# Key and value projections of two attentions as three fp32r products, with the halves made by GpSimd

## What was changed

From the third batch on, the keys and values of the first and fourth attention are made from an upper half (a copy rounded to fp32r) and a lower half (what is left) of the context and of the weights: upper x upper, upper x lower and lower x upper, six fp32r matmuls per tile. GpSimd makes the halves, of the key and value weights once per attention and of the context once per batch from the third on. The lower half of the context overwrites the context in its buffer. The other pieces of the diff count semaphores.

```diff
+            if self.stack:
+                extras[1].append(("half", "k", 1))
+                extras[9].append(("half", "ctx", 2))
+                extras[12].append(("half", "v", 1))
+                for b in range(3, B):
+                    extras[(b - 2) * H + (9 if b % 2 else 3)].append(("half", "ctx", b))
...
+        ctxR = [within(at, f"context_halves{n}", [P, 2, ND, SKE], F32R) for n, at in enumerate((W2A_AT + 6048, CTX_AT))]
+        kvR = {kind: [within(at, f"{kind}_weight_halves{n}", [P, ND, D], F32R) for n, at in enumerate(ats)]
+               for kind, ats in (("k", (W2A_AT + 7552, ND * D)), ("v", (PT_AT, 2 * ND * D)))}
...
+        def halve_in_pool(pool, mark, n, upper, lower, of):
+
+            pool.tensor_copy(upper, of).then_inc(mark, 1)
+            pool.wait_ge(mark, n + 1)
+            pool.tensor_tensor(lower, of, upper.bitcast(F32), ALU.subtract).then_inc(mark, 1)
+
+        def halves_done(t, what, b):
+
+            return t.p0 + (2 if what == "k" else 6 if what == "v" else 4 if b == 2 else 2 + 2 * b)
+
+        def half_in(pool, t, what, b):
+
+            n = halves_done(t, what, b) - 2
+            if what == "ctx":
+                pool.wait_ge(t.ctx_landed[b % 2], landed_context(t, b))
+                raw, halves = ctxT[:, b % 2], [ctxR[n][:, b % 2] for n in range(2)]
+            else:
+                last = t.gen_index("k", 1, t.NO - 1) if what == "k" else t.gen_index("v", 1, NKT - 1)
+                pool.wait_ge(t.gen_ready, t.g0 + last + 1)
+                raw, halves = w_att(t.L, 1 if what == "k" else 2), [kvR[what][n][:, :, :] for n in range(2)]
+            halve_in_pool(pool, padded, n, halves[0], halves[1], raw)
...
+                elif t.stack and b >= 2 and kind in "kv":
+                    if o == 0:
+                        pe.wait_ge(padded, halves_done(t, kind if b == 2 and kind == "v" else "ctx", b))
+                    for c in range(ND):
+                        for wh, ch in ((0, 0), (0, 1), (1, 0)):
+                            flags = dict(start=(c + wh + ch == 0), stop=(c == ND - 1 and wh == 1))
+                            if kind == "k":
+                                m = pe.matmul(dst[:, 0:SKE], kvR["k"][wh][:, c, o * P:(o + 1) * P],
+                                              ctxR[ch][:, b % 2, c, :], **flags)
+                            else:
+                                m = pe.matmul(dst[0:KT + 1, 0:t.VW], ctxR[ch][:, b % 2, c, o * KT:(o + 1) * KT + 1],
+                                              kvR["v"][wh][:, c, :], **flags)
...
             for s in t.plan:
-                if s[0] == "in" and s[2] == t.NI - 2:
+                if s[0] == "half":
+                    half_in(pool, t, s[1], s[2])
+                elif s[0] == "in" and s[2] == t.NI - 2:
                     reciprocal_root_in(pool, t, s[1])
```

More of the change, by code:

```diff
@@ L157, in __init__ @@
             self.s0 = 16 * B if L else 0
+            self.p0 = 2 + (2 + 4 + 2 * (B - 2)) * (L > 0)
             self.stacked, self.stacked8 = sems[f"stacked{L}"], sems[f"stacked8{L}"]
@@ L420, in __init__ @@
         self.pooled, self.upper, self.lower = pooled, upper, lower
-        self.pooled0, self.upper0, self.lower0 = 4, 16 * B, 3 * B
+        self.pooled0, self.upper0, self.lower0 = 2 + 2 + 2 * (4 + 2 * (B - 2)), 16 * B, 3 * B
 MOE_SEMS = dict(
@@ L1435, in gen @@
                     if b == 0 and o == 0:
-                        act.wait_ge(padded, 3)
+                        act.wait_ge(padded, t.p0 - 1 if t.L else 2)
                     ins = act.activation(pad_of(b, o), src[0:KT, 0:D].rearrange("p (j e d) -> p j e d", e=2, d=16), ACT.Copy)
@@ L1456, in att_scalar @@
                         act.wait_ge(t.spilled[0], t.s0 + 16)
-                        act.wait_ge(padded, 4)
+                        act.wait_ge(padded, t.p0)
                         queries_stacked(act, t, 0, range(2, NSTACK))
@@ L1502, in stack_queries @@
                     if b == 0 and t.L:
-                        sp.wait_ge(padded, 4)
+                        sp.wait_ge(padded, t.p0)
                     elif b == 0:
@@ L2313, in halves_by_pool, with next_halves @@
             n = [0]
[L2315 to L2320, removed]
+            def next_halves(upper, lower, of):
+                halve_in_pool(pool, f.pooled, f.pooled0 + n[0], upper, lower, of)
+                n[0] += 2
             if t is not None:
@@ L2326, in halves_by_pool @@
                 freed(pool, t, t.gen_index("n", 3))
-                halve_in_pool(xR[:, 0, 0], xR[:, 0, 1], xnT[:, :, 0:TOK])
+                next_halves(xR[:, 0, 0], xR[:, 0, 1], xnT[:, :, 0:TOK])
                 of = raw_hidden_weights(f)[:, :, 0:POOL_UP * P]
-                halve_in_pool(w1R[0][:, 0], w1R[0][:, 1], of)
-                halve_in_pool(output_weights(0, 0), output_weights(0, 1), raw_output_weights(f)[:, 0, :])
+                next_halves(w1R[0][:, 0], w1R[0][:, 1], of)
+                next_halves(output_weights(0, 0), output_weights(0, 1), raw_output_weights(f)[:, 0, :])
                 return
@@ L2334, in halves_by_pool @@
             for tile in range(1, f.NF):
-                halve_in_pool(output_weights(tile, 0), output_weights(tile, 1), raw_output_weights(f)[:, tile, :])
+                next_halves(output_weights(tile, 0), output_weights(tile, 1), raw_output_weights(f)[:, tile, :])
         def shared_hidden_3(pe, f, s):
```

## The computation

```python
x = x + _L0_xattn_ref(_layernorm(x, axis=-1), ctx_1024, ctx_1024, L0_xattn_W_q, L0_xattn_b_q, L0_xattn_W_k, ...)
...
    qh = (q @ W_q.T + b_q).reshape(Bq, Sq, H, d_k).transpose(0, 2, 1, 3)
    kh = (k @ W_k.T + b_k).reshape(Bq, Sk, H, d_k).transpose(0, 2, 1, 3)
    vh = (v @ W_v.T + b_v).reshape(Bq, Sk, H, d_k).transpose(0, 2, 1, 3)
    scores = jnp.einsum('bhqd,bhkd->bhqk', qh, kh) / math.sqrt(d_k)
    scores = jnp.where(mask == 0, jnp.float32(-jnp.inf), scores)
    attn = jax.nn.softmax(scores, axis=-1)
    context = jnp.einsum('bhqk,bhkd->bhqd', attn, vh)
...
x = x + _L3_xattn_ref(_layernorm(x, axis=-1), ctx_1024, ctx_1024, mask_SxS2_bk0, L3_xattn_Wq, L3_xattn_Wk, ...)
```

## Where the time went without the edit

| | us |
|---|---|
| median of 3 runs | 2339.78 (2339.69 to 2347.0) |
| the profiled execution | 2337.95 |
| its span | 2336.1 |
| TensorE busy | 2202.6 (94%) |
| VectorE busy | 1272.1 (54%) |
| ScalarE busy | 1072.4 (46%) |
| GpSimd busy | 368.1 (16%) |
| fp32 key projection (L1014), 256 records | 95.6 |
| fp32 value projection (L1020), 384 records | 103.4 |

### Its profile

The page is one execution under the profiler, slowest core; times in us unless marked ns, Lnnn a source line. Parts: engine busy times, 40 slices in busy tenths (PEclk is TensorE's granted clock), DMA queues, the critical chain, the costliest instruction groups (busy, mean ns, idle before and its releaser), DMA issues.

```text
span 2336.1 us, 45981 instructions
## 1 busy us (share of the span) xinstructions
PE 2202.6 (94%) x15758; PEld 1746.7 (75%) x15758; DVE 1272.1 (54%) x3563; ACT 1072.4 (46%) x2929; POOL 368.1 (16%) x414
## 2 busy tenths in 40 slices
PE   8999998999988899999999999999959979999998
PEld 6777776677756677778888888888737757787888
DVE  6777773222235622456556556555542237777766
ACT  5777772222223222244444444444402228787863
POOL 1000001111144245200000000000014420000050
PEclk9999999999989899999999999999969989999999
DMA  8766656222245322110000000001231257767601
GB/s 210 193 188 177 162 130 256 90 89 77 83 146 195 124 64 66 51 39 15 20 16 26 12 8 18 12 8 48 95 113 57 65 140 188 190 177 186 164 18 32
DMA packets 154865, 230.61 MB, mean 99 GB/s; under 512 B 66609, under 2 KB 127489, under 8 KB 152337
## 3 DMA queue, kind: packets, MB, share of 16 engines
q1 hardware_dynamic: 142160, 196.07, 29.3%
q0 software_dynamic: 10656, 29.37, 4.0%
q10 hardware_dynamic: 1824, 2.23, 0.3%
HBM read 176.36 MB, written 51.25 MB: 97 GB/s over the span
## 4 chain that ended last, share of the span: by engine, by line
PE 86%; DVE 7%; issue 3%; ACT 1%; DMA 1%; POOL 1%; SPq 1%; ACTq 0%; DVEq 0%; POOLq 0%
PE bank L1109 11%; PE bank L1962 9%; PE bank L1140 7%; PE bank L1995 6%; PE bank L1007 6%; PE bank L1003 6%; PE bank L2027 5%; PE bank L1035 4%; PE bank L1094 4%; PE bank L1087 4%; PE bank L1020 4%; PE bank L992 3%; PE bank L1014 3%; PE bank L2012 3%; PE bank L2351 2%
## 5 line engine op out<-in xcount | busy, mean ns | idle before, releaser
L1109 PE MATMUL bank<-ident,arena 112*125 112x112 f32 x2352 | 377.6, 279 | 4.7 <-DVE arena L1347 0.3
L1109 PEld LDWEIGHTS bank<-ident,arena 112*125 112x125 f32 x2352 | 339.6, 190 | 52.2 <-issue 14.2
L1380 ACT ACTIVATE arena<-arena,mx 112x375 f32<-112x375 f32 x512 | 309.3, 605 | 106.4 <-DVE mx L1326 105.2
L1326 DVE CUSTOM_DVE_ANT_0 arena<-bank,maskf 112x375 f32<-112x375 f32 x512 | 271.5, 542 | 108.1 <-PE bank L1087 106.0
L1087 PE MATMUL bank<-kS,qS 128*112 128x376 f32 x512 | 233.8, 457 | 15.2 <-DMA qS<-query_halves 12.7
L1380 ACT ACTIVATE arena<-bank,mx 112x375 f32<-112x375 f32 x272 | 154.8, 573 | 182.2 <-DVE mx L1338 155.4
L1962 PE MATMUL bank<-arena 128*128 x532 | 231.7, 559 | 2.1 <-ACT arena L2088 2.1
L1347 DVE COPY arena<-bank 125x336 f32<-125x336 f32 x448 | 214.6, 503 | 17.2 <-PE bank L1109 17.2
L1140 PE MATMUL bank<-arena 125*32 125x112 f32 (+1 forms) x4608 | 202.0, 265 | 3.0 <-DVE arena L1347 2.9
L1140 PEld LDWEIGHTS bank<-arena 125*32 125x32 f32 (+1 forms) x4608 | 144.0, 118 | 49.6 <-issue 32.5
L1995 PE MATMUL bank<-arena 128*128 (+1 forms) x672 | 167.1, 380 | 0.0
(11 more groups left out here) (256 smaller groups left out, 3585.3 us busy)
## 6 DMA issues: line engine op xcount, KB each, us to landing
kS<-key_halves SPq DMA_DIRECT2D x256, 188.0 KB, 3.7
key_halves<-arena SPq DMA_DIRECT2D x64, 376.0 KB, 4.1
arena<-in_ctxT SPq DMA_DIRECT2D x62, 376.0 KB, 4.7
arena<-in_f_out SPq DMA_DIRECT2D x21, 768.0 KB, 4.4
qS<-query_halves SPq DMA_DIRECT2D x252, 56.0 KB, 2.2
arena<-in_f_up SPq DMA_DIRECT2D x4, 2816.0 KB, 19.5
arena<-results SPq DMA_DIRECT2D x38, 224.0 KB, 5.2
query_halves<-arena SPq DMA_DIRECT2D x32, 224.0 KB, 3.9
```

The costliest lines, as they stand in the source:

```text
L1109: m = pe.transpose(bank[2 + g % 2][0:KT, k * S:(k + 1) * S], pr[:, g % t.NR, k * KT:(k + 1) * KT], ident[0:S, 0:S])
L1326: dve.tensor_tensor_reduce(sm[:, g % 2, :], bank[g % 2][0:S, 0:SK], maskf[:, :], -t.a["scale"], 3e38, ALU.add, ALU.min, mx[:, g % t.NR:g % ...
L1380: act.activation(pr[:, g % t.NR, :], src, ACT.Exp, bias=mx[:, g % t.NR:g % t.NR + 1], scale=-1.0, accum_out=row_sum(t, b)[:, h:h + 1]).the ...
```

## Timing with the edit

New time over old: 0.9967, so close to no change.

The changed kernel takes 2331.39 us (median of 8 runs, 2330.07 to 2333.81) beside 2339.4 us before (8 runs): a ratio of 0.9967, 95% interval [0.9955, 0.9979], so 8 us faster, where 2311 us was forecast.

What follows compares the result with a forecast made beforehand. TensorE's stream was taken to bound both attentions. Savings of 2 x 0.16 + 3 x 0.26 = 1.10 us a batch, 31 us in all, less perhaps a few us lost, gave 2311 us, 8 times in 10 between 2299 and 2325.

Steps and rivals of the forecast that it cites:

- TensorE busy 97% at full clock, so what shortens its stream shortens the stage.: First attention, 100 to 200 us: TensorE busy 97.08 of 100 us at clock 1.00, so its stream sets the end.
- The fourth attention behaves as the first.: The fourth attention, built alike, was taken to be bound by TensorE too; the saving was counted over two attentions.
- A key group saves 0.16 us.: Keys, two groups a batch: 1.44 us today against 1.28 us for six fp32r matmuls in the third attention.
- A value group saves 0.26 us.: Values, three groups a batch: 1.13 us today against about 0.87 us for six fp32r matmuls, each further one 0.118 us.
- GpSimd's halves cost some 3.5 us a batch, and nothing on the path but a few us.: Cast and subtraction of 128x752 per batch on idle GpSimd: some 3.5 us, no wait expected, perhaps a few us lost.
- The feared way to the other side: GpSimd's halves come late behind layer norm's roots; TensorE waits over 2 us in 28 batches, 56 us, 2365 us; slower 0.04.
- the forecast's sum: Key and value groups in both attentions: 2 x 0.16 + 3 x 0.26 = 1.10 us per batch, 31 us in all.

Runs made afterwards that it cites:

- the products alone: Changed kernel, but GpSimd makes context halves only for each attention's third and fourth batch, and later batches reuse those; 2331.03 us, 0.9954 of the kernel before.

## Afterwards

### Why the prediction was wrong

The forecast was 2311 us; 2331.39 us were measured, a gain of 8 us instead of 28. The main cause of the measured outcome: TensorE's stream in the two attentions did get some 22 us shorter, but two other chains ran close behind it, and they took over. With the fp32r products and almost none of GpSimd's work the kernel gained 10.8 us, not 22. When, with all of GpSimd's work at better places (10.3 us faster than before), two of the three products were left out as well and the stream lost another 79 us, the time fell by only 8.6 us (some 3 to 15 by the intervals). A microsecond of TensorE's stream was worth a tenth of a microsecond there.

- *TensorE busy 97% at full clock, so what shortens its stream shortens the stage.* This step failed. A busy share of 97% says that TensorE hardly stood still, not how far the next limit is. One neighbour is the restacking of queries and keys through memory: in one batch of the kernel with one product of three left 6.3 us for the store, some 5 us of issues, 5.0 us for the keys to land, 16.5 us of a batch of 20 to 22 us. Before it stored the queries, SyncE's queue had 3.6 us of room a batch in the first attention of the kernel before and 0.5 us in the fourth. The other is VectorE between the last head of a batch and the output product. TensorE already waited 6.6 us for it in the fourth attention, and 8.6 us after (1900 to 2240 us), with another 4.1 us for the rows of the layer norm. With one product of three left, TensorE waited 9.0 us in the first attention and 15.8 us in the fourth for stacked keys, where the kernel before has no such wait.
- *The fourth attention behaves as the first.* It didn't. Between the transposes of the first and the last batch's heads, the first attention fell from 307.18 to 300.67 us and the fourth from 297.18 to 295.32 us. It has the tighter queue, and there the subtraction meets the layer norm. No run parts the two.
- *A key group saves 0.16 us.* Slightly undersized: 0.20 us in the mean, with the score product behind it, which starts earlier after fp32r records than after fp32 ones.
- *A value group saves 0.26 us.* Twice too large: 0.13 us in the mean, with the score product behind it. A group of six takes 0.95 us, one record some 0.13 us, and not 0.118. The row that it was sized from has the same 256 moving columns but 112 weight columns instead of 126 and other neighbours; which of these counts is not shown. Together 0.8 us a batch instead of 1.10, 22 us instead of 31.
- *GpSimd's halves cost some 3.5 us a batch, and nothing on the path but a few us.* The size was 2.6 us (1.80 for the subtraction, as scaled, and 0.81 for the cast, less than half of what was scaled up). It cost 4.2 us when GpSimd made all halves and TensorE kept fp32 products (1.6 to 6.8 us by the interval), in the form that the forecast named only in passing: VectorE's normalisations didn't finish while a subtraction of GpSimd ran (from 353 to 565 ns in the mean in the first attention, from 407 to 732 ns in the fourth, the longest 1.44 us). With the halves at other places the kernel came to 10.3 us below the one before, as with the products alone; beside the 8 us of the change this difference isn't clear of the noise. The feared way to the other side, TensorE waiting for late halves, didn't happen: no wait for GpSimd is among TensorE's.

Of the 31 us of the forecast's sum, then, 9 were never in the stream, about 4 went to GpSimd's subtraction, and the larger part of the rest, 22 - 10.8 = 11 us, to the chains behind TensorE. How these 11 us divide is not shown by a run, as none takes one of the chains away alone, but one trace gives an estimate. With the products alone TensorE's waits for VectorE's normalised heads and their transposes (oT) were 4.3 us longer than in the kernel before in the first attention (60 to 340 us, from nothing) and about 1 us longer in the fourth (1900 to 2240 us, 7.8 beside 6.6), and those for stacked keys 6.2 us longer in the fourth (from nothing). The clock's share was small: the granted clock was 0.99 instead of 1.00 in both stages of that trace, and in the mean of all runs it was that of the kernel before to 0.001 (0.970 and 0.971). With the heads' steps moved later in the plan, the kernel before took 2381.81 us, as VectorE then stood waiting for the output product, and that told nothing of the shares.

### What to carry to other kernels

Before you price a shorter stream on a busy engine, read the room of the chains beside it: what each queue waits for and how long per batch, and above all how long its own transfers and issues add up to per batch. Where a second chain takes 16 us of a batch of 20 and has half a microsecond of room, as here, don't expect a gain of 0.8 us a batch to come through whole. Work that is handed to an idle GpSimd isn't free even there. Place it where VectorE runs nothing with all its operands on SBUF, as a plan of fixed slots allows: here that brought VectorE's operation on the heads back from 565 to 354 ns in the first attention.

### What the runs showed that was not expected

- VectorE's TENSOR_SCALAR from SBUF to SBUF waited for GpSimd's subtraction to end: all 12 that began during one, in the two attentions of the changed kernel, ended 0.15 us after it (one took 1.39 us instead of 0.35). Its operations that read PSUM kept their means (541 and 539 ns, 504 and 502 ns).
- A wait of TensorE of 2.41 us, at a granted clock of 1.00, was followed by a fall to 0.50 within 2 us of its end, and the batch took 24.11 us instead of some 20.2. In the first attention of the same kernel the clock fell behind a wait of only 0.76 us. The Trainium skill, "TensorE: Matmul & The Clock Gate", section "Part 1: The HAM clock gate", says that TensorE's clock is 1.2 GHz after idleness and 2.4 GHz under sustained work; the trace agrees as far as each fall follows a wait; which waits bring one is not shown here.
- A score product behind an fp32 key group has a span of 0.62 us, behind an fp32r key group 0.33 us.
